# Two-round graph message passing and a pair convolution: the first 64 edge tiles of round 1 gathered as raw node rows, counters and the partition column in PSUM

## The diff under test

Round 1's gathers from the message table drop from 98 iterations of 16 tiles to 94. The first 64 tiles are gathered from a table of the raw input rows, while the transformation of all nodes is under way, into columns of the node buffer that the transformation has read. For that table TensorE transposes the input, ScalarE copies it to staging and 25 stores write it to HBM, ahead of the first normalisation. In each of the first 64 iterations of the round one raw tile is transposed, normalised, transformed to 640 columns, biased, multiplied by a mask of its edge types and summed over the types; every eight tiles are then summed through a one-hot matrix. The ranking of edges still covers all tiles, so some halves rank two. The loads of constants and edges move to ScalarE's queue. In round 2 the pair of counters (lanes) lies in PSUM, which leaves two banks for the sums of the four slots. In the convolution the partition number that the targets are compared with is read from PSUM, by a tensor_tensor in place of a tensor_scalar.

```diff
+RAW_ITERS = (4, 0)
+RAW_TILES = RAW_ITERS[0] * ITER_TILES
...
+        node_rows = nc.dram_tensor("node_rows", (NPAD, D), f32).ap()
...
+        raw_rows = [c[:, 0:RAW_TILES * P].rearrange("p (t n) -> p t n", n=P) for c in (buf_x, buf_a)]
+        row_stages = [buf_a[:, i * WIDE:(i + 1) * WIDE] for i in range(6, CHUNKS)] + [
+            x_onehot[:, 2, :], x_onehot[:, 3, :], work[:, 8 * WIDE:9 * WIDE], work[:, 9 * WIDE:10 * WIDE],
+            edge_rows[:, 3 * WIDE + P:4 * WIDE + P], onehot[:, :, :, :].rearrange("p h t n -> p (h t n)")[:, COLS:COLS + 2 * P]]
+        raw_mask = span_bc[:, 0:RAW_TILES * T].bitcast(f32).rearrange("p (n t) -> p n t", t=T)
+        raw_type = span_bc[:, RAW_TILES * T:RAW_TILES * (T + 1)].bitcast(f32)
+        raw_biased, raw_picked = (work[:, 2320 + i * TD:2320 + (i + 1) * TD].rearrange("p (t d) -> p t d", t=T) for i in range(2))
...
+        raw_hot = work[:, WIDE:WIDE + COLS_HALF].rearrange("p (t n) -> p t n", n=WINDOW)
...
-        lanes = work[:, 3 * WIDE + 2 * HOT:3 * WIDE + 4 * HOT].rearrange("p (j n) -> p j n", j=2)
...
-        ps_sums = [[bank[:, j * WINDOW:(j + 1) * WINDOW] for j in range(2)]
-                   for bank in (ps_b[0], ps_b[1], ps_b[3], ps_a[0][:, WIDE:2 * WIDE])]
+        sum_banks = [(ps_b[0], ps_b[1], ps_b[3], ps_a[0][:, WIDE:2 * WIDE]), 2 * (ps_b[3], ps_a[0][:, WIDE:2 * WIDE])]
+        ps_sums = [[[bank[:, j * WINDOW:(j + 1) * WINDOW] for j in range(2)] for bank in of_pass] for of_pass in sum_banks]
+        lanes = ps_a[2].rearrange("p (j n) -> p j n", j=2)[:, :, 0:HOT]
         ps_extra = ps_b[2]
+        ps_node_rows = ps_b[2:4]
+        ps_raw, ps_raw_turned = ps_a[1][:, 0:TD], ps_a[1][:, WIDE + 2 * P:WIDE + 3 * P]
+        ps_raw_sums = [ps_b[2][:, (2 + j) * WINDOW:(3 + j) * WINDOW] for j in range(2)]
...
+        ps_part = ps_b[3][:, WIDE - P - 1:WIDE - P]
...
@@ sync: what stands ahead of the stores of the messages @@
-            for t, name in ((gamma[0], "g1"), (beta[0], "be1"), (w_types[0], "w1T"), (gamma[1], "g2"),
-                            (beta[1], "be2"), (w_types[1], "w2T"), (w_in, "W_in"), (wf2, "Wf2"),
-                            (bias, "bo2"), (wo1, "Wo1"), (bo1, "bo1"), (wo2, "Wo2")):
-                sp.dma_start(t[:, :], dram[name]).then_inc(s_const_in, 16)
-
-            sp.dma_start(bf2[:, :], dram["bf2"].rearrange("o d -> d o")).then_inc(s_const_in, 16)
-            sp.dma_start(wf1[0:RBF, :], dram["Wf1"]).then_inc(s_const_in, 16)
-            sp.dma_start(wf1[RBF:RBF + 1, :], dram["bf1"]).then_inc(s_const_in, 16)
-            for t, name, n in ((b_types[0], "b1", TD), (b_types[1], "b2", TD)):
-                sp.dma_start(t[:, :], dram[name].broadcast_to([P, n])).then_inc(s_const_in, 16)
-            for t, name in ((type_tiles, "etype"), (src_idx[:, :], "src"), (dst_tiles, "dst"), (cutoff[:, :], "cutoff")):
-                sp.dma_start(t, dram[name]).then_inc(s_edges_in, 16)
+            for m in range(CHUNKS):
+                blocks = min(4, BLOCKS - 4 * m)
+                sp.wait_ge(s_node_staged, m + 1)
+                sp.dma_start(node_rows[m * WIDE:m * WIDE + blocks * P, :].rearrange("(b p) n -> p b n", p=P),
+                             row_stages[m % len(row_stages)][:, 0:blocks * P].rearrange("p (b n) -> p b n", b=blocks)
+                             ).then_inc(s_node_out, 16)
...
@@ gpsimd @@
-                for r in turns(pool, 0, ITERS // 2):
+                for r in turns(pool, 0, (ITERS - RAW_ITERS[p]) // 2):
...
+            def gather_raw(p, source):
+                for t in range(RAW_ITERS[p] * ITER_TILES):
+                    if t % GROUP_TILES == 0:
+                        pool.wait_ge(s_h_ready[p], t + GROUP_TILES)
+                    nc.gpsimd.indirect_dma_start(
+                        raw_rows[p][:, t, :], None, source,
+                        bass.IndirectOffsetOnAxis(ap=src_idx[:, t:t + 1], axis=0),
+                    ).then_inc(s_raw_in, 16)
...
+            pool.wait_ge(s_edges_in, 64)
+            pool.wait_ge(s_node_out, 16 * CHUNKS)
+            gather_raw(0, node_rows)
             nc.gpsimd.memset(buf_a[:, :], 0.0).then_inc(s_clear[0], 1)
...
@@ scalar: ahead of the round 1 normalisation, with the loads that sync had issued @@
+                act.dma_start(t, dram[name]).then_inc(s_edges_in, 16)
+
+            for m in range(CHUNKS):
+                blocks = min(4, BLOCKS - 4 * m)
+                act.wait_ge(s_node_turned, m + 1)
+                nc.scalar.activation(row_stages[m % len(row_stages)][:, 0:blocks * P], ps_node_rows[m % 2][:, 0:blocks * P],
+                                     ACT.Copy).then_inc(s_node_staged, 1)
...
+                for t in range(RAW_ITERS[rnd] * ITER_TILES):
+                    n = rnd * RAW_TILES + t
+                    act.wait_ge(s_raw_turned, n + 1)
+                    if n >= 2:
+                        act.wait_ge(s_raw_mm, n - 1)
+                    nc.scalar.activation(h_stage[:, t % 2, :], ps_raw_turned, ACT.Relu,
+                                         bias=bn_shift[:, 0:1], scale=bn_scale[:, 0:1]).then_inc(s_raw_h, 1)
...
@@ vector @@
+                link(nc.vector.scalar_tensor_tensor(out=raw_type, in0=src_idx[:, 0:RAW_TILES], scalar=float(-T),
+                                                    in1=msg_idx[:, 0:RAW_TILES], op0=ALU.mult, op1=ALU.add))
+                for t in range(T):
+                    link(nc.vector.tensor_scalar(raw_mask[:, :, t], raw_type, float(t), None, ALU.is_equal))
...
+            def ranked_with(p, k):
+                raw = 2 * RAW_ITERS[p]
+                n = k - raw
+                first = n + min(n // HALF_TILES, raw)
+                return range(first, first + 1 + (n % HALF_TILES == HALF_TILES - 1 and n // HALF_TILES < raw))
...
+            def bias_raw(p, t):
+                n = p * RAW_TILES + t
+                dve.wait_ge(s_raw_mm, n + 1)
+                if n:
+                    dve.wait_ge(s_raw_picked, n)
+                nc.vector.tensor_tensor(raw_biased, ps_raw.rearrange("p (t d) -> p t d", t=T),
+                                        b_types[p][:, :].rearrange("p (t d) -> p t d", t=T), ALU.add).then_inc(s_raw_biased, 1)
+
+            def pick_raw(p, t):
+                n = p * RAW_TILES + t
+                dve.wait_ge(s_raw_biased, n + 1)
+                if n:
+                    dve.wait_ge(s_raw_rows, n)
+                nc.vector.tensor_tensor(raw_picked, raw_biased, raw_mask[:, t, :].unsqueeze(2).broadcast_to([P, T, D]),
+                                        ALU.mult).then_inc(s_raw_picked, 1)
+
+            def message_raw(p, t):
+                dve.wait_ge(s_raw_picked, p * RAW_TILES + t + 1)
+                nc.vector.tensor_reduce(raw_rows[p][:, t, :], raw_picked.rearrange("p t d -> p d t"), AX.X, ALU.add
+                                        ).then_inc(s_raw_rows, 1)
+
+            def onehot_raw(p, half):
+                n = p * (RAW_TILES // HALF_TILES) + half
+                if n:
+                    dve.wait_ge(s_raw_agg, n)
+                shape = [P, HALF_TILES, WINDOW]
+                nc.vector.tensor_tensor(
+                    raw_hot, ps_iota.unsqueeze(1).broadcast_to(shape),
+                    dst_local[:, half * HALF_TILES:(half + 1) * HALF_TILES].unsqueeze(2).broadcast_to(shape),
+                    ALU.is_equal).then_inc(s_raw_hot, 1)
+
+            def accumulate_raw(p, acc, half, added):
+                bases = nc.values_load_multi_w_load_instructions(
+                    base_row[0:1, 2 * half:2 * half + 2], engines=[mybir.EngineType.DVE], min_val=0, max_val=N - WINDOW,
+                    skip_runtime_bounds_check_because="computed as a minimum with N - WINDOW")[1]
+                dve.wait_ge(s_acc[p], added + SUMS)
+                n = p * (RAW_TILES // HALF_TILES) + half
+                dve.wait_ge(s_raw_agg, n + 1)
+                for j in range(2):
+                    if n or j:
+                        dve.wait_ge(s_raw_acc, 2 * n + j)
+                    at = acc[:, ds(bases[j], WINDOW)]
+                    nc.vector.tensor_tensor(at, at, ps_raw_sums[j], ALU.add).then_inc(s_raw_acc, 1)
+                dve.wait_ge(s_raw_acc, 2 * n + 2)
...
@@ vector, the branch of round_half without windows beyond @@
+                    ranked = ranked_with(p, k)
+                    t = r - RAW_ITERS[p] - 1
+                    if h == 0 and 0 <= t < raw:
+                        bias_raw(p, t)
+                    build_onehot(p, k + AHEAD, (2 * u + h + AHEAD) % 4)
+                    if h == 1 and 0 <= t < raw and t % HALF_TILES == HALF_TILES - 1:
+                        onehot_raw(p, t // HALF_TILES)
+                    for m in ranked:
+                        if p == 1 and m == 2 * FIRST_ITERS:
+                            load_lanes(1)
+                        rank_half(p, m // 2, m % 2, int(m >= 2 * FIRST_ITERS))
+                        if p == 1 and m != ranked[-1]:
```

(159 more changed lines are left out.)

98 lines of the change are left out of this document (50 added, 48 removed).

## The program it belongs to

```python
def _round(x, w, b, gamma, beta, src, dst, etype):        # layer 0, twice
    h = relu(_bn(x, gamma, beta))                         # statistics over the nodes
    h = einsum('nd,od->no', h, w) + b                     # 128 -> 5 * 128
    msg = h.reshape(N, 5, 128)[src, etype]                # 200,000 gathered rows
    return segment_sum(msg, dst, num_segments=N)

x = layernorm(x + round2(round1(x)) + x)                  # each _round has its own weights
# layer 1, ssp(z) = softplus(z) - log 2
W_ij = (ssp(f_ij @ Wf1 + bf1) @ Wf2 + bf2) * cutoff
out = segment_sum((x @ W_in)[dst] * W_ij, src, num_segments=N)
x = layernorm(x + ssp(out @ Wo1 + bo1) @ Wo2 + bo2)
```

## The kernel as it stood

| what | value |
|---|---|
| time, median of 3 runs | 6686.94 us (6684.47 to 6691.79) |
| profiled execution, span | 6686.3 us |
| POOL busy | 4678.1 us, 70% |
| PE busy | 3948.5 us, 59% |
| DVE busy | 3416.8 us, 51% |
| ACT busy | 1519.0 us, 23% |
| chain that ended last | POOL 59%, issue 19%, PE 13%, ACT 6% |
| DMA in round 1's gathers (1000 to 1600 us) | busy share 0.20, 53 GB/s |

### One profiled run, no edit

How to read it: one execution, slowest core, us unless ns; L and a number is a source line. 1 busy time by engine, 2 the same in 40 slices (tenths; PEclk the granted TensorE clock), 3 DMA queues, 4 the chain that set the end, 5 groups by cost and what they waited for, 6 DMA issues and landing times.

```text
span 6686.3 us, 63908 instructions
## 1 busy us (share of the span) xinstructions
PE 3948.5 (59%) x16455; PEld 2721.1 (41%) x16455; DVE 3416.8 (51%) x7053; ACT 1519.0 (23%) x3693; POOL 4678.1 (70%) x4809
## 2 busy tenths in 40 slices
PE   6444444444445634443444455677777779999897
PEld 3333333333333333333333344433223236666596
DVE  7333333333334655555555566544333347777697
ACT  2000000000001100000000000276666656666504
POOL 2777777777775477777777777677777777777604
PEclk9555555555556755555555576699998989999999
DMA  7222212221123411111111233333333347777696
GB/s 276 53 53 53 52 53 53 53 53 52 52 52 104 158 51 51 51 52 51 51 52 51 67 89 88 88 115 111 109 110 109 109 151 220 219 218 218 205 317 201
DMA packets 407018, 714.05 MB, mean 107 GB/s; under 512 B 104014, under 2 KB 180848, under 8 KB 405938
## 3 DMA queue, kind: packets, MB, share of 16 engines
q1 hardware_dynamic: 255764, 387.89, 18.5%
q0 software_dynamic: 150912, 322.24, 16.7%
HBM read 509.82 MB, written 199.90 MB: 106 GB/s over the span
## 4 chain that ended last, share of the span: by engine, by line
POOL 59%; issue 19%; PE 13%; ACT 6%; DVE 2%; DMA 1%; DVEq 0%; POOLq 0%; SPq 0%; ACTq 0%
POOL edge_rows L523 23%; POOL sorted_rows L566 12%; POOL buf_a L523 12%; POOL buf_x L523 11%; PE banks L1497 4%; PE banks L1531 3%; PE banks L1486 3%; PE banks L1375 3%; ACT edge_rows L662 1%; ACT buf_a L662 1%; ACT work L641 1%; DVE work L1152 1%; ACT work L636 1%; ACT work L644 1%; PE banks L1377 1%
## 5 line engine op out<-in xcount | busy, mean ns | idle before, releaser
L523 POOL DMA_INDIRECT edge_rows<-messages,idx_stage x1568 | 1520.9, 970 | 687.8 <-issue 477.3
L1401 PE MATMUL banks<-onehot,edge_rows 128*128 128x128 f32 x3136 | 793.0, 433 | 1175.4 <-DMA edge_rows<-messages,idx_stage 1154.2
L1401 PEld LDWEIGHTS banks<-onehot,edge_rows 128*128 128x128 f32 x3136 | 681.0, 320 | 1299.5 <-DMA edge_rows<-messages,idx_stage 1278.1
L566 POOL DMA_INDIRECT sorted_rows<-edge_rows,idx_stage x784 | 766.8, 978 | 273.9 <-issue 238.4
L566 POOL DMA_INDIRECT sorted_rows<-buf_a,idx_stage x784 | 764.2, 975 | 255.5 <-issue 246.5
L523 POOL DMA_INDIRECT buf_a<-messages,idx_stage x784 | 772.9, 986 | 238.9 <-issue 238.9
L523 POOL DMA_INDIRECT buf_x<-messages,idx_stage x784 | 747.0, 953 | 238.9 <-issue 238.9
L951 DVE TENSOR_TENSOR buf_a<-buf_a,banks 128x128 f32 x392 | 113.2, 289 | 1303.1 <-PE banks L1401 1262.2
L1401 PE MATMUL banks<-x_onehot,buf_x 128*128 128x128 f32 x1568 | 406.8, 441 | 582.0 <-DMA buf_x<-messages,idx_stage 582.0
L1401 PE MATMUL banks<-x_onehot,buf_a 128*128 128x128 f32 x1568 | 389.0, 426 | 573.3 <-DMA buf_a<-messages,idx_stage 573.3
L1401 PEld LDWEIGHTS banks<-x_onehot,buf_x 128*128 128x128 f32 x1568 | 349.1, 328 | 639.6 <-DMA buf_x<-messages,idx_stage 639.6
(11 more groups left out here) (165 smaller groups left out, 6127.6 us busy)
## 6 DMA issues: line engine op xcount, KB each, us to landing
buf_a<-sorted_rows SPq DMA_DIRECT2D x593, 288.0 KB, 4.0
messages<-work SPq DMA_DIRECT2D x196, 320.0 KB, 2.2
buf_a<-dst_rows SPq DMA_DIRECT2D x198, 256.0 KB
buf_a<-in_attr SPq DMA_DIRECT2D x198, 128.0 KB
buf_a<-h_in SPq DMA_DIRECT2D x396, 64.0 KB
edge_rows<-messages,idx_stage POOLq DMA_INDIRECT x1568, 2.5
buf_x<-messages,idx_stage POOLq DMA_INDIRECT x784, 2.5
buf_a<-messages,idx_stage POOLq DMA_INDIRECT x784, 2.5
```

Source lines behind the costliest of these rows:

```text
L523: nc.gpsimd.indirect_dma_start(gathered[p][h][:, t, :], None, source, bass.IndirectOffsetOnAxis(ap=idx_stage[:, h, t:t + 1], axis=0),).the ...
L566: nc.gpsimd.indirect_dma_start(sorted_rows, bass.IndirectOffsetOnAxis(ap=idx_stage[:, 2 * u + h, t:t + 1], axis=0), msg_halves[2 * u + h][ ...
L1401: last = nc.tensor.matmul(ps_sums[slot][j], rows_in_slot[:, j * GROUP_TILES + t, :], hot[:, j * GROUP_TILES + t, :], start=(t == 0), stop= ...
```

## Measured

The edit saved 1.7% of the run time.

The changed kernel takes 6571.52 us (median of 8 runs, 6569.04 to 6577.61) against 6688.73 us before: a ratio of 0.9826, with a 95% interval of 0.9815 to 0.9837, or 117 us less. That is 1.7% faster.

The account below looks back on a forecast made before the run. GpSimd's row-by-row issue was taken to set the pace where the change acts. The terms -80 + 22 + 12 - 40 - 5 = -91 us gave 6596 us, with a range of 6555 to 6645 us.

Parts of the forecast that it names:

- the 80 us for the 64 steps: Round 1: sixty-four tiles leave its gathers at 1.255 us each, moving into GpSimd's idle 98 us before the first gather; -80 us.
- GpSimd sets the pace in both rounds: Both rounds: GpSimd's row-by-row issue sets the pace, 1.255 us per tile in round 1, 1.285 us in round 2.
- A start about 22 us later: Before the first gather: input competes with edge loads, node rows are stored first, raw gathers meet table stores; +22 us.
- About 12 us lost in round 1 to gathers held up by the mask product: Round 1's raw tiles: the mask product, a full VectorE operation on SBUF operands, may hold up a gather; +12 us.
- the feared 3 us more for each iteration: Round 1, strongest way to slower: raw tile's chain doesn't fit between waits, over 3 us on 64 iterations, 190 us; slower 0.05.
- 40 us back in round 2: Round 2: 30 ns more per tile, 47 us over 1568 tiles, put down to counter products; counters in PSUM give -40 us.
- 5 us net in the convolution: Convolution: comparison from PSUM saves collisions against a slower operation; -5 us net.

## Looking back

### Why the prediction was right

It forecast 6596 us, 91 us less, in a range of 6555 to 6645 us; measured were 6571.5 us, 117 us less. The main cause of the outcome is that each indirect DMA that GpSimd issues is a step of its pace, and the change took 64 such steps out of round 1 (73 us less there, 16 us of it given back by a later start) and shortened the 1568 gathers of round 2 from 985 to 953 ns in the mean, 51 us in all, by moving VectorE's counters to PSUM. With the counters alone put back in SBUF the kernel took 6623.6 us, 52 us more in round 2 (0.9900 of the time before in place of 0.9826), and with 32 raw tiles in place of 64 round 1 grew by 36 us. Beside the 80 us for the 64 steps the forecast's sum had four terms, and all four erred to the same side, by 24 us together, which the range covered.

1. *GpSimd sets the pace in both rounds, 1.255 us for each tile in round 1: right.* Sixty-four steps are 80 us. That they fitted ahead of the table was partly luck. The forecast had them and the memset of 10.8 us start with the idle 98 us, at 44.8 us; but GpSimd first waited for the stored rows and the transformed columns until 58.2 us, so the memset ended at 149.1 us, 6 us past the 143.1 us at which the first table gather had started before. It cost nothing only because the table itself came later, at 159.4 us.
2. *A start about 22 us later: the direction right, the size 16.3 us, the reason wrong.* The prediction named DMA traffic: input against loads, stores of the node rows, raw gathers against table stores. That the sum of these guesses came near is luck. The traces show the first normalisation's last step at 45.0 us against 29.6 us, which is 15.4 of the 16.3 us, because ScalarE first issues the loads, until 23.3 us, then copies the node rows, until 42.7 us, and only then takes the square root that the normalisation needs. The DMA engines were indeed busy at 0.99 in the first 100 us, but the column statistics, which need the whole input, were done at 28.0 us against 28.6 before, the table took 114.4 us from the normalisation's last step on against 113.5, and with half as many raw gathers the first table gather came at 160.1 us, no earlier than at 159.4 us.
3. *About 12 us lost in round 1 to gathers held up by the mask product: the mechanism right, the size 7 us.* Round 1 fell by 73.1 us where 64 steps are worth 80. With the biased rows in PSUM, so that the product reads one input from there, round 1 fell by another 6.9 us and the mean gather from 960 to 952 ns. The 20 us of an iteration held the raw tile's chain of transpose, normalisation, transformation and three VectorE operations with no wait on GpSimd's side (between two gathers of the round it is never idle for over 0.31 us); the feared 3 us more for each iteration, 6785 us in all, did not come.
4. *40 us back in round 2: the term that was most undersized.* It was 51 us. The excess of round 2's step over round 1's, 1.285 against 1.255 us, was read as 47 us, and only 40 of them were taken. The stretch that was read (2400 to 3000 us) understates it: over the whole round the mean gather took 985 ns, 31 ns more than round 1's 954, and the change brought it to 953, so all came back. The two banks that the sums lost to the counters cost nothing: with two banks and the counters in PSUM the step is 1.255 us, and between 3000 and 3500 us TensorE waits for gathered rows alone.
5. *5 us net in the convolution: 7 us by the traces before and after, 5 to 9 us with the comparison alone changed back.* The 5 us stood without a working. The comparison became slower, 679 ns from 505 ns in the mean (4400 to 5000 us), and that cost nothing visible: VectorE is busy for 626 of 1000 us there.

The traces give how a gather is held. This is the product of the counters and the two gathers that it overlaps, in the timeline of the kernel before:

```profile
3181.92 0.95 POOL L523 DMA_INDIRECT buf_a<-messages,idx_stage  x1 [0.30 <-issue]
...
3182.70 0.97 DVE L866 TENSOR_TENSOR work<-work 128x784 f32<-128x784 f32 x1
...
3183.17 1.32 POOL L523 DMA_INDIRECT buf_a<-messages,idx_stage  x1 [0.30 <-issue]
```

In round 2 before the change a product that ends d us after a gather's start leaves it d + 0.82 us long: d = 0.37 goes with 1.19 us, 0.50 with 1.32, 0.64 with 1.46. All 178 gathers of the round that met a product lie within 0.01 us of this. Free, a gather takes 0.951 us. So, by these numbers, the gather stands still from about 0.13 us after its start until the product is over. Of 156 gathers from 3000 to 3200 us 19 were held, for 4.7 us in all, 30 ns for each of the 156.

This bears on a rule in the Trainium skill, page "SBUF — State Buffer", section "Who interferes with whom": a VectorE instruction with two SBUF inputs contends with a GpSimd instruction that reads SBUF, and the later one blocks until the first is over. The trace agrees where the product starts first, for the indirect DMAs here, which read their row numbers from SBUF: 1.32 us against 0.95 us at the same phase. It differs where the gather starts first, and there the measurement decides: 181 of round 2's 196 products before the change began 0.18 us or more into a gather that was still under way, as the one above did, and all of them took 0.96 to 0.97 us and those gathers 0.95 to 0.96, so neither waited. The same section has tensor_scalar among the operations that can enter a mode that takes the shared ports; the trace agrees, with 1.15 us for a scatter that met one, and with 117 of 1568 scatters over 0.985 us where the comparison is a tensor_scalar, against one where it is a tensor_tensor with one input in PSUM.

### What to carry to other kernels

Where GpSimd's issue of indirect DMAs is the pace, count its steps first: a stretch in which it waits for a table can take steps whose data exist already, if the other engines' slack can redo the work. Then look at the mean of one step by stage. If it differs between stages with the same DMA, look for a VectorE operation with all inputs in SBUF that overlaps a step's start, and move one input to PSUM. Work put ahead of a chain on an engine that takes its instructions in order delays the chain by what it runs past the chain's own inputs: here ScalarE was through with its copies at 42.7 us, and the statistics that its next step needs had been ready at 28.0 us.

### What was not expected of the hardware

A VectorE operation of 0.35 us holds a gather too, if it is under way at the start. With the biased rows in PSUM one gather of 399 between 400 and 900 us was still held, by the 16-bit count, which has both inputs in SBUF (timeline of that kernel):

```profile
691.26 0.35 DVE L911 TENSOR_TENSOR first_place<-first_place,work 128x392 bf16<-128x392 bf16 x1
691.40 1.03 POOL L542 DMA_INDIRECT edge_rows<-messages,idx_stage  x1 [0.30 <-issue]
```

The count ends 0.21 us after the gather's start, and 0.21 + 0.82 = 1.03 us. In round 1 of the kernel before, the counts held nothing between 500 and 700 us (none of 161 gathers over 1.0 us), but over the whole round they held 23 gathers, nearly all of them after 1630 us. What a count costs depends on its phase against the gathers, and this phase drifts within one kernel. Over the whole round the counts cost 3 to 4 us in the kernel before as in the changed one.

Nor does it take two SBUF inputs. In round 2 of the changed kernel 12 gathers still took over 1.0 us; nine of them met a copy of a single SBUF column to SBUF (timeline of the changed kernel, POOL's and VectorE's rows):

```profile
3702.32 0.40 DVE L1068 COPY buf_x<-zero_col 128x512 f32<-128x512 f32 x1
3702.35 1.19 POOL L542 DMA_INDIRECT buf_a<-messages,idx_stage  x1 [0.30 <-issue]
```

The copy ends 0.37 us after the gather's start, and 0.37 + 0.82 = 1.19 us.
